# A two-group recurrence: the gate's product in halves, GpSimd's sums in one operation

## The diff under test

The products of the two halves `m` go to banks of PSUM of their own, and TensorE signals after each half instead of after both. VectorE waits for each half and multiplies it with the gate by itself: two operations of 128 elements a partition in place of one of 256. GpSimd waits for both of ScalarE's scalings of a group and adds both halves in one operation of 256 elements, in place of two of 128.

```diff
-        pred = ps("pred", [P, 2, 512])
+        pred = ps("pred", [P, 2, DH, 512])
...
-        TURN = 2
+        TURN = 2 * DH
...
-                        vec.wait_ge(pred_ready[g], n * S + t + 1)
-                        turn.add(nc.vector.tensor_tensor(bent[:, g, :, :], pred[:, g, 0:DH * GL].rearrange("p (m c) -> p m c", m=DH),
-                                                         at_step(gain, g, t), ALU.mult))
+                        for m in range(DH):
+                            vec.wait_ge(pred_ready[g], (n * S + t) * DH + m + 1)
+                            turn.add(nc.vector.tensor_tensor(bent[:, g, m, :], pred[:, g, m, 0:GL], at_step(gain, g, t)[:, m, :], ALU.mult))
...
-                                ins = nc.tensor.matmul(pred[:, g, m * GL:(m + 1) * GL], k["wr"][:, q, m * P:(m + 1) * P],
+                                ins = nc.tensor.matmul(pred[:, g, m, 0:GL], k["wr"][:, q, m * P:(m + 1) * P],
                                                        state[:, g, q, :], start=(q == 0), stop=(q == DH - 1))
-                        ins.then_inc(pred_ready[g], 1)
+                            ins.then_inc(pred_ready[g], 1)
...
-                        for m in range(DH):
-
-                            pool.wait_ge(kept_ready[g], (n * (S + 1) + t) * DH + m + 1)
-                            ins = nc.gpsimd.tensor_tensor(free[:, g, m, :], kept[:, g, m, :], at_step(drive, g, t)[:, m, :], ALU.add)
-                        ins.then_inc(free_ready[g], 1)
+                        pool.wait_ge(kept_ready[g], (n * (S + 1) + t + 1) * DH)
+                        nc.gpsimd.tensor_tensor(free[:, g, :, :], kept[:, g, :, :], at_step(drive, g, t), ALU.add).then_inc(free_ready[g], 1)
```

## The computation

```python
def step(h, inp):
    x_t, z_t = inp                      # z = sigmoid(x @ Wg.T + bg)
    pred_x = h @ Wr.T + br
    error = x_t - pred_x
    h_new = decay_factor * h + one_minus * (z_t * error)
    return (h_new, h_new)
_, ys = jax.lax.scan(step, h0, (x_t_first, z_t_first))
...
x = x + _L0_attn_ref(_layernorm(x), ...)   # norm of y, @ Wo.T + bo
x = x + _L0_ffn_ref(_layernorm(x), ...)    # attention + top-2 of 8 experts
```

## Where the time went without the edit

| | |
|---|---|
| time, median of 3 runs | 2833.18 us (2831.42 to 2834.25) |
| time of the profiled execution, and its span | 2830.99 us, 2829.1 us |
| the four sweeps, 106 to 421 us | 315 us |
| busy in these 315 us: PE, DVE, ACT, POOL | 267.93, 231.24, 245.87, 251.89 us |
| VectorE's product `bent` (L298) | 256 of 424 ns |
| VectorE's subtraction, the new state (L305) | 256 of 471 ns |
| GpSimd's sum `free` (L352) | 512 of 516 ns |
| ScalarE's scaling `kept` (L328) | 528 of 393 ns |

### Its profile

The page is one execution under the profiler, slowest core; times in us unless marked ns, Lnnn a source line. Parts: engine busy times, 40 slices in busy tenths (PEclk is TensorE's granted clock), DMA queues, the critical chain, the costliest instruction groups (busy, mean ns, idle before and its releaser), DMA issues.

```text
span 2829.1 us, 49364 instructions
## 1 busy us (share of the span) xinstructions
PE 2672.8 (94%) x17696; PEld 1302.6 (46%) x17696; DVE 1151.4 (41%) x2432; ACT 2375.2 (84%) x3212; POOL 328.2 (12%) x564
## 2 busy tenths in 40 slices
PE   6888887799999999999999999999999999999999
PEld 3577776643333334533333345333333453333333
DVE  7677778652222223622222236222222362222222
ACT  5678774279999997799999986999999769999998
POOL 0377782400000001000000000000000010000000
PEclk9999998899999999999999999999999999999999
DMA  3000003670404002804040018040400191404000
GB/s 124 4 0 0 0 0 131 230 181 1 58 1 72 1 16 73 202 8 57 1 73 1 8 57 221 13 58 1 72 1 8 40 231 20 58 1 58 1 9 23
DMA packets 78296, 149.55 MB, mean 53 GB/s; under 512 B 9816, under 2 KB 39768, under 8 KB 73368
## 3 DMA queue, kind: packets, MB, share of 16 engines
q1 hardware_dynamic: 78104, 146.96, 23.2%
HBM read 95.35 MB, written 51.45 MB: 52 GB/s over the span
## 4 chain that ended last, share of the span: by engine, by line
PE 77%; DVE 3%; ACT 1%; issue 1%; DVEq 0%
PE att_pv_ps L1065 34%; PE att_s_ps L1054 24%; PE att_x_ps L1086 14%; PE pr_q_ps L780 2%; PE att_x_ps L1074 1%; PE pr_v_ps L789 1%; DVE pr_piece L895 1%; DVE pr_peaks L897 0%; PE pr_xT_ps L761 0%; ACT att_probs L1121 0%; ACT pr_piece L823 0%; DVE xt L849 0%; PE pr_xT_ps L776 0%; ACT xt L805 0%; DVE pr_more L869 0%
## 5 line engine op out<-in xcount | busy, mean ns | idle before, releaser
L1121 ACT ACTIVATE att_probs<-att_s_ps 128x1024 f32<-128x1024 f32 x2048 | 1938.8, 1032 | 139.1 <-PE att_s_ps L1054 85.2
L1065 PE MATMUL att_pv_ps<-att_probs,values 128*17 128x512 f32 x8192 | 985.0, 598 | 0.0
L1054 PE MATMUL att_s_ps<-qst,kst 50*128 50x512 f32 x4096 | 739.5, 445 | 3.6 <-ACT att_probs L1121 2.3
L1159 DVE TENSOR_TENSOR att_biased<-att_x_ps,att_bpair 128x512 f32<-128x512 f32 x256 | 177.0, 691 | 1128.7 <-PE att_x_ps L1086 1122.4
L1054 PEld LDWEIGHTS att_s_ps<-qst,kst 50*128 50x128 f32 x4096 | 328.9, 186 | 651.0 <-ACT att_probs L1121 618.0
L1086 PE MATMUL att_x_ps<-att_wp,xt 128*128 128x512 f32 x1536 | 424.5, 411 | 0.0
L1065 PEld LDWEIGHTS att_pv_ps<-att_probs,values 128*17 128x17 f32 x8192 | 187.7, 96 | 484.1 <-issue 302.5
L1086 PEld LDWEIGHTS att_x_ps<-att_wp,xt 128*128 128x128 f32 x1536 | 268.3, 188 | 115.2 <-issue 69.9
L320 PE MATMUL sweep_pred<-state,wr 128*128 128x128 f32 x2048 | 267.9, 285 | 53.8 <-DVE state L305 34.2
L320 PEld LDWEIGHTS sweep_pred<-state,wr 128*128 128x128 f32 x2048 | 243.6, 195 | 78.7 <-DVE state L305 57.8
L352 POOL TENSOR_TENSOR sweep_free<-sweep_kept,drive 128x128 f32<-128x128 f32 x512 | 251.9, 516 | 167.6 <-ACT sweep_kept L328 165.2
(11 more groups left out here) (139 smaller groups left out, 1137.0 us busy)
## 6 DMA issues: line engine op xcount, KB each, us to landing
pieces<-pr_piece SPq DMA_DIRECT2D x64, 512.0 KB, 4.1
qst<-pieces SPq DMA_DIRECT2D x72, 256.0 KB
kst<-pieces SPq DMA_DIRECT2D x72, 256.0 KB
xy<-in_x SPq DMA_DIRECT2D x16, 512.0 KB, 7.8
proj_x<-in_x SPq DMA_DIRECT2D x16, 512.0 KB, 3.9
x<-proj_x SPq DMA_DIRECT2D x16, 512.0 KB, 2.9
acc<-x SPq DMA_DIRECT2D x16, 512.0 KB, 5.8
att_wpair<-in_wexp SPq DMA_DIRECT2D x16, 512.0 KB, 26.2
```

Source lines behind the costliest of these rows:

```text
L1054: ins = nc.tensor.matmul(s_ps[:, u % BANKS, h, :], kst[rows, g % 2, pair, kt * P:(kt + 1) * P], qst[rows, g % 2, pair, it * SPAN:(it + 1) ...
L1065: ins = nc.tensor.matmul(pv_ps[32 * h:32 * h + VC, :], values[:, kt, g * GH + h, :], probs[:, (2 * key + h // 2) % SLOTS_OF_PROBS, h % 2, ...
L1121: nc.scalar.activation(probs[:, u % SLOTS_OF_PROBS, :, :], s_ps[:, u % BANKS, :, :], ACT.Exp, scale=HD ** -0.5).then_inc(a["exp_done"].sem, 1)
L1159: nc.vector.tensor_tensor(biased[:], x_ps[:], bpair[:, g % 2, :], ALU.add).then_inc(a["x_taken"].sem, 1)
```

## Timing with the edit

New time over old: 1.0084, so slower.

The changed kernel takes 2856.7 us (median of 4 runs, 2855.28 to 2858.46) against 2832.3 us: a ratio of 1.0084, 95% interval 1.0072 to 1.0097, so 24.4 us slower. Most of the loss lies in the sweeps. In the two profiled executions their first and last matmuls start at 106.5 and 419.3 us before and at 106.9 and 440.5 us after: 312.8 and 333.6 us, 20.8 us more. From that last matmul's start to the end, where nothing was changed, it is 2409.8 us before and 2415.6 after; over the eight traces of this case this stretch lies between 2409.8 and 2416.7 us, and no run shows why.

What follows compares the result with a forecast made beforehand. The prediction took the loop over ScalarE and GpSimd to bound the sweeps: 2.29 us plus 0.05 for overlap is 2.34 against 2.28 a step, 0.06 x 128 = 7 us more than before, giving 2840 us, range 2816 to 2856.

Steps and rivals of the forecast that it cites:

- the suspicion of GpSimd's wide sum: In the sweeps, GpSimd's one sum waits for the second scaling and ends at 254.84 to 254.90, hiding the halves' gain.
- the term for the overlap of that sum with VectorE's subtraction: In each sweep step, GpSimd's sum beside VectorE's subtraction was allowed 0.05 us more, raising the step to 2.34 us.
- A half product takes 0.29 us: VectorE's gate product in the sweeps: 0.42 us for 256 elements, less 128 at about a nanosecond each.
- The wide sum takes 0.73 to 0.79 us undisturbed: GpSimd's sum of 256 elements in the sweeps, estimated between 456 ns for 128 and 2356 ns for 1024.
- A step takes 2.28 us, 128 times: A step of both groups in the four sweeps before the change, read from TensorE's turns at 250.91 and 253.18.
- The loop over ScalarE and GpSimd is 2.29 us undisturbed and hides the halves' gain: In the sweeps, 0.03 + 0.70 + 0.25 + 0.76 + 0.10 + 0.45 us from scalings through sum to new state.
- A short overlap of sum and subtraction adds 0.05 us a step, 7 us in all: In the sweeps, the overlap makes the 2.29 us loop 2.34; 0.06 x 128 = 7 us more for the kernel.
- Without GpSimd's delay TensorE's and VectorE's loop would be 2.14 us and 18 us would go: The faster case in the sweeps: a sum of 0.70 us or less, ending near 2815 us; chance of faster 0.32.

## Afterwards

### Why the prediction was wrong

The prediction said: slower, 2840 us, range 2816 to 2856. Measured were 2856.7 us, 24.4 more than before and just past the upper end. The direction was right, and so was the suspicion of GpSimd's wide sum. The step that failed is the term for the overlap of that sum with VectorE's subtraction: 0.05 us a step was allowed, and some 0.20 was measured.

**The main cause.** VectorE's subtraction that makes the new state reads both operands from SBUF, and so does GpSimd's sum. Where they run together the one that starts second is stretched: in the changed kernel a sum of 0.73 us took 0.98 (started 0.03 us behind a subtraction), and in one of the four sweeps a subtraction of 0.42 us took 0.96 (started some 0.05 us behind a sum). Both lie on the way to the next state, so the stretch goes into the step: 2.40 us in three sweeps and 2.80 in the third, where the kernel before had 2.39, 2.30, 2.27 and 2.40. With the product with the gate written to PSUM, and nothing else altered in the changed kernel, all 256 sums took 722 to 732 ns, all subtractions 420 to 422, the step 2.27 us in every sweep, and the kernel 2828.6 us: the whole loss is gone. The wide sum put alone into the kernel before took 2848.7 us against 2834.3; the halves alone took 2831.3.

The kernel before had met the same stretching: in its sweeps of 2.39 and 2.40 us the subtractions of one group took 0.56 to 0.57 us in the median. So a part of what PSUM brings is no loss of this change; how large a part is not shown, as the kernel before was not run with the product in PSUM.

The Trainium skill, page "SBUF — State Buffer", section "Who interferes with whom", says that a VectorE instruction with two inputs in SBUF contends with a GpSimd instruction that reads SBUF, that one with at most one such input does not (outside modes that this operation, `tensor_tensor`, does not have), and that the one that comes first keeps the shared port for its whole length while the other is blocked. By that rule moving one operand to PSUM ends the contention, and the traces agree: 0.98 and 0.96 us fall to 0.73 and 0.42. They agree that the second waits for the end of the first: of the subtractions that began while a sum ran, all 127 in the kernel before ended 0.28 to 0.29 us behind the sum, however late they had begun. They differ in what is then left to do: 0.28 us of a subtraction of 0.42, and 0.58 of a sum of 0.73. So the sum that started 0.03 us behind a subtraction lost 0.25 us, not the remaining 0.39.

**Point by point.**

- *A half product takes 0.29 us.* Measured 291 ns.
- *The wide sum takes 0.73 to 0.79 us undisturbed.* Measured 728 ns.
- *A step takes 2.28 us, 128 times.* So it was near 251 us, where it was read, and in two of the four sweeps; in the other two it was 2.39 and 2.40.
- *The loop over ScalarE and GpSimd is 2.29 us undisturbed and hides the halves' gain.* Not borne out. With the wide sum alone two sweeps ran at 2.24 and 2.25 us a step, so that loop is no longer than this. With the product in PSUM the step was 2.27 us, but group 0's subtraction started 0.14 us behind the sum, where 0.09 was enough elsewhere, and 0.19 behind the second half, as with the halves alone: register instructions in VectorE's own queue held it.
- *A short overlap of sum and subtraction adds 0.05 us a step, 7 us in all.* This is the step that failed. From the first to the last matmul the sweeps took 333.6 us in the changed kernel and 308.2 with the product in PSUM: 25.4 us, 0.20 a step. The prediction counted on a short overlap. In the changed kernel the sum starts with a subtraction: group 1's sum gained 0.25 us in each step of 2.40, and a subtraction 0.54 in each of 2.80.
- *Without GpSimd's delay TensorE's and VectorE's loop would be 2.14 us and 18 us would go.* As the sum of durations it holds, but not for the halves as written: by themselves they gave a step of 2.28 us. Two things were left out. Register instructions between the second half and the subtraction left VectorE idle for 0.19 us instead of 0.04. And with these gone, the earlier subtraction met GpSimd's sums and took 0.60 us, in one sweep 0.69, in place of 0.43 to 0.44, at 2833.7 us. With the product in PSUM as well the step was 2.12 us and the kernel took 2809.1 us, 22.6 less than before. Whether PSUM alone would have brought a part of this, with the halves and two sums, was not run.

That the sum now starts later does not cost by itself: in the run with the product in PSUM it too waited for both scalings, and the kernel was 0.2% faster than before.

### What to carry to other kernels

Before two engines' operations are merged or moved, look at what they will run beside: here a GpSimd sum and a VectorE subtraction, both with all operands in SBUF, cost each other up to 0.56 us, and one operand put into PSUM ended it for 9 ns more a half product (291 to 300 ns). Read a step in every sweep before a price is built on it: one window showed 2.28 us, and half of the sweeps ran at 2.40. Splitting an operation so that it starts earlier paid here only once the queue's own register work was out of the way and the next operation met no sum; count the register instructions between the last piece and what waits for it, and let waits share a target. When an experiment moves a wait, read again what the new first wait is: here the halves started 0.25 us behind the end of the history copy, and later than before.

### What the runs showed of the hardware that was not expected

- The stretched one depends on who starts first, down to hundredths of a microsecond: started 0.02 us behind a sum, the subtraction took 0.98 us. In the profiled execution of the kernel with the wide sum alone two sweeps ran at 2.24 and 2.25 us a step and two at 2.80, some 17 us a sweep apart. Its runs lay between 2842 and 2864 us, which by this estimate would fit one or two such sweeps, but only that one execution was profiled. The runs of the two kernels with the product in PSUM lay within some 7 and 3 us.
- A shorter operation need not let the next one start earlier: from the start of the last product to the subtraction it was 0.46 us with a product of 0.42 us, and 0.48 us with a half of 0.29.
- From the end of a scaling on ScalarE to GpSimd's sum it was 0.17 to 0.25 us in the stretches shown, and the signal is the small part of it. In the kernel before a scaling ended at 253.56 us; the register instruction of GpSimd that waits for it started at 253.59, and the sum, behind more register and set-up instructions of GpSimd's queue, at 253.81. From GpSimd's sum to VectorE's subtraction it was 0.09 us at the least.
